# A graph network kernel: source counts moved into later sweeps, edge lists gathered as one array

### What is the reference?

```python
x = layernorm(x + L0(x, edges, edge_weight))   # attention: softmax of q[dst].(k[src]+w*We) over each dst
x = layernorm(x + L1(x, edges, edge_attr_32))  # sum over dst of W2 relu(W1 [x[src], x[dst], attr]), then Wu, relu
x = layernorm(x + L2(x, edges, weight, attr))  # sum over dst of cutoff(weight) * filter(attr) * h[src]
x = layernorm(x + L3(x, src, dst))             # means of feat_in[src] by dst and of feat_out[dst] by src, GRU cell
```

### What was edited?

Counts by source leave the qkv sweep: 25 of them stand in the output sweep and 24 in the layer 1 sweep, one beside every second tile, and the part of the list stage that used them becomes `stage_src_lists` ahead of the layer 1 edge stage. Source, destination and weight are laid out by the host as rows of one array, `edges`, and gathered by 7 indirect transfers instead of 21. The query columns are made within `stage_lists`; the gathers of the first four attention batches are issued there as soon as `gather_i` is there. The cutoff moves into the edge stage of layer 1, and the weights of layer 0 are loaded in the setup stage. The diff, cut:

```diff
             sp.dma_start(c.x[:, 0:N // P, :], t["x"][0:whole, :].rearrange("(t p) f -> p t f", p=P)).then_inc(loaded, 16)
             sp.wait_ge(cleared, 2)
             sp.dma_start(c.x[0:N - whole, N // P, :], t["x"][whole:N, :]).then_inc(loaded, 16)
+            for to, of in first_weights:
+                sp.dma_start(to, of).then_inc(weights, 16)
             sp.wait_ge(loaded, 16 * (len(loads) + 2))
+            sp.wait_ge(weights, 16 * len(first_weights))
...
             act.wait_ge(loaded, 16 * (len(loads) + 2))
-            act.activation(c.src_f, c.src_i, ACT.Copy).then_inc(copied, 1)
             act.activation(c.dst_f, c.dst_i, ACT.Copy).then_inc(copied, 1)
...
+            def query_part(piece):
+                at = slice(piece * PIECE, (piece + 1) * PIECE)
+                done(dve.tensor_tensor(by_we[:, :, :], q_full[:, at, 0:F], over(c.w["we"][:, :], PIECE), ALU.mult))
+                done(dve.tensor_reduce(q_full[:, at, F:QW], by_we[:, :, :].rearrange("p t (h d) -> p t h d", d=D), AX_X, ALU.add))
+
+            def take(name):
+                dve.wait_ge(m, M["turned" + name])
+                for h, (a, b) in enumerate(((0, 512), (512, TILES))):
+                    got = turned[name][:, h, 0:b - a]
+                    if name == "src":
+                        ins = dve.tensor_scalar(c.gather_i[:, a:b], got, float(N - 1), None, ALU.min)
+                    elif name == "dst":
+                        ins = dve.scalar_tensor_tensor(out=c.local_d[:, a:b], in0=bucket_f[:, a:b], scalar=-float(P), in1=got,
+                                                       op0=ALU.mult, op1=ALU.add)
+                    else:
+                        ins = dve.tensor_copy(c.weight[:, a:b], got)
+                    done(ins, f"took{name}")
+
...
             done(dve.tensor_scalar(cols_i[:, :], cols_f[:, :], float(E - 1), None, ALU.min), "columns")
-            dve.wait_ge(m, M["dbucket"])
+            query_part(0)
+            query_part(1)
+            dve.wait_ge(m, M["bucket"])
...
             done(dve.tensor_scalar(c.order_whole, psc[96:97, 64:64 + NB], float(NB - 2), None, ALU.min), "ordered")
 
-
-            tiles_of("s")
-            dve.wait_ge(m, M["sbucket"])
-            for h in range(2):
-                at = slice(h * half, (h + 1) * half)
-                done(dve.tensor_copy(c.bucket_s[:, at], psb[64:65, h, 0:half]))
-            done(dve.tensor_scalar(slot0[:, :], c.ident[0:NB, 0:NB], small["s"][0:NB, 4:5], float(P), ALU.mult, ALU.mult))
-            done(dve.tensor_copy(own[:, :], count["s"][:, :]))
-            done(dve.tensor_tensor(own[:, 1:NB], count["s"][:, 1:NB], count["s"][:, 0:NB - 1], ALU.subtract), "own")
-            dve.wait_ge(m, M["base"])
-            done(dve.tensor_scalar(c.base[:, :], ps[:, 64:64 + NB], -1.0, None, ALU.add))
+            take("src")
...
+            take("dst")
+            take("w")
+            done(dve.tensor_scalar(c.edge0, mask[32:33, :], float(E - 1), None, ALU.min))
+            done(dve.tensor_copy(c.bucket_d, bucket_f[0:1, :]))
+            for piece in range(2, NT // PIECE):
+                query_part(piece)
...
         @block.gpsimd
         def _(pool):
             pool.wait_ge(v, V["columns"])
-            for f, name in enumerate(["src", "dst", "w"]):
-                table = flat[name].rearrange("(e one) -> e one", one=1)
-                for k in range(JC):
-                    to = fields[:, 2, k, :] if name == "w" else fields_i[:, f, k, :]
-                    pool.indirect_dma_start(to, None, table, bass.IndirectOffsetOnAxis(cols_i[:, k:k + 1], 0))\
-                        .then_inc(gathered[f], 16)
+            for k in range(JC):
+                pool.indirect_dma_start(fields_i[:, k, :, :].rearrange("p e f -> p (e f)"), None, c.edges,
+                                        bass.IndirectOffsetOnAxis(cols_i[:, k:k + 1], 0)).then_inc(gathered, 16)
+            pool.wait_ge(v, V["tooksrc"])
+            gather_rows(pool, c, c.kv, c.kv_ring, c.kv_arrived, [], range(R))
 
         @block.sync
...
         def _(act):
+            act.wait_ge(gathered, 16 * JC)
             for f in range(2):
-                act.wait_ge(gathered[f], 16 * JC)
-                act.activation(fields[:, f, :, :], fields_i[:, f, :, :], ACT.Copy).then_inc(floats, 1)
-            act.wait_ge(v, V["sine_arg"])
-            act.activation(mask2, mask, ACT.Sin, scale=3.141592653589793).then_inc(sined, 1)
+                act.activation(fields[:, f, :, :], fields_i[:, :, :, f], ACT.Copy).then_inc(floats, 1)
+            act.activation(fields[:, 2, :, :], fields_i[:, :, :, 2].bitcast(F32), ACT.Copy).then_inc(floats, 1)
...
+def count_bucket(c, dve, key, counts, junk, counted, b):
+
+    if b >= NB:
+        return
+    at_least(dve, counted, b if counts is c.dst_counts or b < NT // 2 else b - NT // 2, None)
+    dve.tensor_scalar(junk, key, c.bounds[:, bass.ds(b, 1)], 0.0, ALU.is_lt, ALU.add, accum_out=counts[:, bass.ds(b, 1)]).then_inc(counted, 1)
...
                     at_least(dve, multiplied, k + 1, tick)
                     vector(dve, k, po[:, q, :]).then_inc(vec, 1)
+                    if beside:
+                        beside(dve, k)
                 staggered(dve, NT, G, [(0, take)])
...
+            def sine(k, i, r):
+                if k == CUT_AT + 5:
+                    act.wait_ge(cut, 4)
+                    act.activation(whole, phase, ACT.Sin, scale=3.141592653589793).then_inc(sined, 1)
...
+                if layer == 1 and CUT_AT <= k < CUT_AT + 4:
+                    cut_off(k - CUT_AT)
+                if layer == 1 and CUT_AT + 8 <= k < CUT_AT + 10:
+                    cut_off(k - CUT_AT - 4)
...
+        weights = []
+        for n in ("wq", "wk", "wv", "wskip", "wo", "we", "gamma", "beta"):
+            of = t["L0_" + n]
+            c.w[n] = ctx.enter_context(nc.sbuf_tensor("l0_" + n, [P, of.shape[1]], F32))
+            weights.append((c.w[n][:, :], of if of.shape[0] > 1 else of.broadcast_to([P, of.shape[1]])))
+        stage_setup(nc, c, t, weights)
+        c.kv_ring = ctx.enter_context(nc.sbuf_tensor("kv_ring", [P, R, U, 2 * F], F32))
+        c.kv_arrived = [c.semaphore(f"kv_arrived{r}") for r in range(R)]
...
-        counted, tick = c.semaphore("counted"), c.semaphore("counted_tick")
+        counted = c.semaphore("counted")
...
-              store=keep, beside=lambda dve: count_edges(c, dve, junk, counted, tick))
-        stage_lists(nc, c, t)
-        piece_stage(nc, c, "query", [
-            ("v", lambda e, at: e.tensor_tensor(by_we[:, at, :], q_full[:, at, 0:F], over(c.w["we"][:, :], PIECE), ALU.mult)),
-            ("v", lambda e, at: e.tensor_reduce(q_full[:, at, F:QW], by_we[:, at, :].rearrange("p t (h d) -> p t h d", d=D), AX_X, ALU.add)),
-        ])
+              store=keep, beside=lambda dve, k: count_bucket(c, dve, c.dst_f, c.dst_counts, junk, counted, k))
+        stage_lists(nc, c, t, q_full)
         stage_attention(nc, c)
-        load_whole(nc, c, arena(c, B2_0, [NT, F]), c.skip, "skip")
+        src_i, src_f = arena(c, QUERY0, [CHUNK], I32), arena(c, B1_0 + NT * F, [CHUNK])
+        load_whole(nc, c, arena(c, B2_0, [NT, F]), c.skip, "skip", also=(src_i, c.src.rearrange("(p n) -> p n", p=P)))
+        c.src_f = src_f
...
+            ("v", lambda e: e.tensor_copy(src_f, src_i)),
         ])
+        src_counted = c.semaphore("src_counted")
         sweep(nc, c, "wo", [(lambda k: at_tile(heads, k), P)], [(None, bias(c, "L0_bo"), 0, F), (0, c.w["wo"][:, :], 0, F)],
-              vector=lambda e, k, po: e.tensor_tensor(at_tile(y, k), po[:, 0:F], at_tile(c.x, k), ALU.add))
+              vector=lambda e, k, po: e.tensor_tensor(at_tile(y, k), po[:, 0:F], at_tile(c.x, k), ALU.add),
+              beside=lambda dve, k: count_bucket(c, dve, src_f, c.src_counts, arena(c, ACC0, [CHUNK]), src_counted, k // 2) if k % 2 == 0 else None)
         norm_stage(nc, c, "norm0", y, heads, small, affine=(c.w["gamma"][:, :], c.w["beta"][:, :]), plus=arena(c, ACC0, [NT, F]))
...
-            sp.wait_ge(loaded, 16)
+            sp.dma_start(*also).then_inc(loaded, 16)
+            sp.wait_ge(loaded, 32)
+
...
+def stage_src_lists(nc, c, before, previous, w_both, b_both):
+
...
+        @block.tensor
+        def _(pe):
+            s = small[0:NB, :]
+            pe.matmul(ps[0:NB, 0:1], c.src_counts[:, :], c.ones[:, 0:1], start=True, stop=True).then_inc(m, 1)
+            pe.matmul(pw[:, 0:F], c.w["w2"][:, :], c.w["wu"][:, :], start=True, stop=True).then_inc(made, 1)
+            pe.matmul(pw[:, F:2 * F], c.w["b2_col"][:, 0:1].broadcast_to([P, P]), c.w["wu"][:, :], start=True, stop=True).then_inc(made, 1)
+            pe.wait_ge(v, ENDS)
+            pe.matmul(ps[0:NB, 1:2], previous[0:NB, 0:NB], s[:, 0:1], start=True, stop=True).then_inc(m, 1)
+            pe.wait_ge(v, TILED)
+            pe.matmul(ps[0:NB, 2:3], before[0:NB, 0:NB], s[:, 3:4], start=True, stop=True).then_inc(m, 1)
+            pe.wait_ge(v, PAST)
```

(83 more changed lines are left out.)

245 lines of the change are left out of this document (112 added, 133 removed).

### What does the profiler show before the change?

One profiled execution on the slowest core, in us unless ns is written; L12 is line 12 of the kernel. 1 busy time (PEld: TensorE's weight loads), 2 busy tenths in 40 slices (PEclk: granted clock), 3 DMA queues, 4 the chain that ended last, 5 costly groups with the idle time before them and its releaser, 6 DMA issues. The chain is left out here.

```text
span 6547.1 us, 91069 instructions
## 1 busy us (share of the span) xinstructions
PE 4018.2 (61%) x20074; PEld 3234.0 (49%) x20074; DVE 3878.2 (59%) x11265; ACT 2734.9 (42%) x6459; POOL 4495.1 (69%) x4599
## 2 busy tenths in 40 slices
PE   4466666643666666678888885344334366666565
PEld 4355655642555555555666564333333356554443
DVE  7777777766788778666666663111111266665554
ACT  2488888832111111135555552111111266654443
POOL 1677777724777777767777775777777766666665
PEclk7688788866888888868888886555555588887776
DMA  3344444432555555632222224223222244441113
GB/s 93 101 133 132 132 133 131 131 50 57 141 138 134 138 137 134 143 60 72 72 72 72 71 72 81 76 77 77 76 76 75 75 127 127 127 117 52 49 49 43
DMA packets 469767, 630.03 MB, mean 96 GB/s; under 512 B 118491, under 2 KB 324970, under 8 KB 469238
## 3 DMA queue, kind: packets, MB, share of 16 engines
q0 software_dynamic: 155776, 345.75, 21.3%
q1 hardware_dynamic: 313463, 278.47, 16.1%
HBM read 485.92 MB, written 141.13 MB: 96 GB/s over the span
## 5 line engine op out<-in xcount | busy, mean ns | idle before, releaser
L712 POOL DMA_INDIRECT gl_ring_f<-table,gather_i x880 | 854.3, 971 | 480.5 <-PE gl_sum_f L2038 250.5
L712 POOL DMA_INDIRECT e_ring<-table,gather_i x880 | 922.0, 1048 | 276.6 <-issue 267.7
L1912 POOL DMA_INDIRECT rows_by_src<-rs_out,key x880 | 867.8, 986 | 320.6 <-issue 261.4
L712 POOL DMA_INDIRECT e_ring<-filter_rows,gather_i x880 | 880.7, 1001 | 301.2 <-issue 267.7
L712 POOL DMA_INDIRECT at_ring<-keys_values,gather_i x880 | 863.3, 981 | 302.1 <-issue 241.9
L1882 PE MATMUL rs_ph<-nodes,rs_hot_t 128*128 x1760 | 448.8, 436 | 683.0 <-ACT rs_out L1899 659.5
L1882 PEld LDWEIGHTS rs_ph<-nodes,rs_hot_t 128*128 128x128 f32 x1760 | 386.6, 324 | 745.6 <-issue 745.5
L1843 DVE TENSOR_SCALAR rs_hot_t<-rs_rows,part 128x512 f32<-128x512 bf16 x220 | 114.4, 521 | 983.4 <-PE rs_ph L1882 967.4
L1390 PE MATMUL e_pa<-e_msg,e_hot 128*128 128x128 f32 x3520 | 582.7, 319 | 150.4 <-DVE e_msg L1563 139.9
L1390 PEld LDWEIGHTS e_pa<-e_msg,e_hot 128*128 128x128 f32 x3520 | 533.0, 232 | 177.1 <-DVE e_msg L1563 166.2
L761 DVE TENSOR_TENSOR arena<-arena,e_pa 128x128 f32 x1760 | 495.6, 282 | 112.9 <-PE e_pa L1390 36.5
(11 more groups left out here) (441 smaller groups left out, 9939.7 us busy)
## 6 DMA issues: line engine op xcount, KB each, us to landing
rows_by_src<-e_filler SPq DMA_DIRECT2D x220, 260.0 KB
gl_ring_r<-rows_by_src SPq DMA_DIRECT2D x220, 260.0 KB
at_rows<-local_rows SPq DMA_DIRECT2D x220, 128.0 KB
e_rows<-local_rows SPq DMA_DIRECT2D x220, 128.0 KB
rs_rows<-local_rows SPq DMA_DIRECT2D x220, 128.0 KB
e_attr<-edge_attr SPq DMA_DIRECT2D x880, 25.0 KB
at_ring<-keys_values,gather_i POOLq DMA_INDIRECT x880
e_ring<-table,gather_i POOLq DMA_INDIRECT x880
```

What stands on the lines that cost most here:

```text
L712: pool.indirect_dma_start(ring[:, r, u, :], None, table, bass.IndirectOffsetOnAxis(index, 0)).then_inc(arrived[r], 16)
L1912: pool.indirect_dma_start(table, bass.IndirectOffsetOnAxis(place, 0), out[:, r, u, :], None, bounds_check=SLOTS - 1, oob_is_err=False).the ...
```

### How fast was the old version?

| | us |
|---|---|
| median of the timed runs | 6553.97 |
| the profiled execution, its own time | 6548.79 |
| its span | 6547.1 |
| qkv sweep: first work, TensorE's end, VectorE's end | 30.4, 94.2, 140.5 |
| list stage: first column gather issued, last one | 155.34, 180.88 |
| query stage | 201.77 to 215.8 |
| first attention gather issued, first attention product on VectorE | 216.76, 235.62 |
| skip table loaded after the attention | 1395.12 to 1409.67 |
| output sweep | 1444.2 to about 1469 |
| layer 1 sweep, then its two small products | 1569 to 1602, to 1605.7 |
| layer 1 edge stage begins | 1607.4 |

### What was expected?

The prediction took the kernel, where the change acts, as a chain of short stages each waiting for the one before. Savings of 75 us (44, 6, 25) against 39 us coming back gave 36 us faster, 6518 us, range 6495 to 6545.

### Faster or slower?

Change in run time: -0.25%.

The changed kernel takes 6539.75 us (median of 19 runs, 6535.7 to 6550.85) against 6558.78 us for the kernel before in the same comparison (19 runs, 6546.47 to 6569.82). The ratio is 0.9975, with a 95% interval of 0.9968 to 0.9982: about 16 us faster (12 to 21), where 36 had been forecast.

What follows compares the result with a forecast made beforehand.

Steps and rivals of the forecast that it cites:

- The list stage starts about 97 instead of 141, and the weights loaded in the setup save 6 more: Qkv sweep and setup: fewer VectorE counts save 44 us, and weight loads riding behind the node load another 6 us.
- The attention prelude starts 50 us after the list stage's start, not 75: List and query stages: 7 gather issues instead of 21 bring gather_i after about 27 us, not 41; 25 us saved.
- The early gathers are worth nothing more: Attention start: no further gain, since the first product waits 19 us for VectorE's own prelude.
- The output sweep and the layer 1 sweep lose 18 and 10 us: Later sweeps: two tiles with a count need about 1.7 us of VectorE, against 0.89 and 1.24; some 18 and 10 us lost.
- The source lists cost 6 us, load and cast 2 to 3: Source list stage: about 6 us over the two small products it takes in; source load and cast 2 to 3 us.
- The sum: Whole kernel: 75 us saved against 39 us coming back, so 36 us faster.
- the cutoff in layer 1: Layer 1: the cutoff moved there costs about 2 us.
- The rival: Whole kernel: 30 to 40 us more and an unchanged pace of the attention's start give 6570 us; chance of slower 0.04.
- the lower clock in both sweeps: Output and layer 1 sweeps: TensorE, held back by counts, stays at the lower clock; part of 30 to 40 us more.
- the sine's table swaps: Layer 1: the moved sine's table swaps disturb the layer; part of 30 to 40 us more.
- extra VectorE steps: Layer 1: six added VectorE steps disturb the layer; part of 30 to 40 us more.

### Why was the prediction right in direction and more than twice too large?

The kernel became about 16 us faster, where 36 had been forecast. The main cause of the gain is that 49 counts by source left the qkv sweep, where VectorE had held up everything, for two later sweeps: with them put back beside that sweep the kernel took 6552.88 us, a ratio to the kernel before of 1.0004 (0.9994 to 1.0014) against 0.9975, so about 19 us over the changed kernel. That run understates the move, since its counts alternated between destination and source and went at 1.00 us each, not at the 1.12 of the kernel before; in the old order 98 counts take 11.9 us more, so the move is worth about 31 us, an estimate. The main cause of the miss is that GpSimd's indirect gathers, which pace the attention and layers 1 and 2, are dearer in the changed kernel: their median went from 944 to 946 ns to 953 to 955, their busy time by 8.6, 15.6 and 6.9 us.

- "The list stage starts about 97 instead of 141, and the weights loaded in the setup save 6 more": right. It starts at 90.48 instead of 141.03, 50.5 us sooner; 50 was forecast, the two terms together.
- "The attention prelude starts 50 us after the list stage's start, not 75": 56.0, so 19.1 us instead of 25. VectorE is done at 141.9, 51 us in, but the early gathers hold the stage open to 143.4. With them moved back to the attention, it begins at 142.2.
- "The early gathers are worth nothing more": right. With them issued in the attention instead, the ratio to the kernel before is 0.9976 (0.9966 to 0.9986; 0.9975, 0.9968 to 0.9982, with them), and the last attention gather starts at 1281.4 us instead of 1281.6. The four us by which they hold up the stage and what they save cancel out.
- "The output sweep and the layer 1 sweep lose 18 and 10 us": right in kind, too high. VectorE does set their pace now, at 1.40 us for two tiles and a count, not 1.7, for 12.2 and 2.6 us. Behind a tile's step a count holds VectorE for 1.00 us, not for the 1.12 of counts that wait for each other, and a tile's own step costs 0.20 us back to back, less than its 0.29 us as the trace shows one alone.
- "The source lists cost 6 us, load and cast 2 to 3": 9.7 and about 1.5 (what the stretch from the skip table's load to the end of the output sweep grew by beyond the sweep's 12.2).
- The sum has no term for the gathers of the attention and of layers 1 and 2, and puts the cutoff in layer 1 at 2 us: this is the step that failed. The gathers took 31.1 us more of GpSimd's time, and the moved cutoff brought table loads that cost 5.7 us. Up to layer 1's first gather the kernel was 40.7 us ahead (38 by the forecast without those 2 us). At layer 2's last it was 12.6 ahead. Of the 28.1 us, 15.5 went within layer 1's gathers, 5.7 at its end and 6.9 within layer 2's. The attention's dearer gathers are in the 40.7 already: its stretch from the first product to the last gather is 4.5 us longer. That 40.7 came so near 38 is in part luck: the sweeps cost 13 us less than forecast, and against that stood 6 us less from the attention's prelude, 4 more for the source lists and the attention's own loss.
- The rival, 6570 us by the lower clock in both sweeps, by the sine's table swaps and extra VectorE steps in layer 1, and by an attention that starts no sooner, was real in one part. The granted clock of the sweeps was 0.91 and 0.89, not 0.5. The table swaps happened, 24 loads of 1283 ns each on ScalarE, and cost 5.7 us: with one line that sets the table of logarithm and exponential again behind the sine, layer 1's end took 43.0 us as before. The extra VectorE steps show no cost: with the cutoff back in the list stage layer 1's gathers were busy for 936.8 us, against 937.6. The attention began 69.7 us sooner, and the rival had no dearer gathers either.

The Trainium skill's "ScalarE: Activation LUTs", section "What ACT_TABLE_LOAD costs", gives about 1283 ns for a load and some 1380 ns of draining with it; the trace has the same 1283, and no run here shows the second part by itself. By the section "Table sets: the hidden batching unit" of that page, functions should be grouped by set; the run with the added line agrees, with 24 loads gone and 5.7 us of layer 1's end back in its trace. In this kernel the loads were hidden wherever gathers set the pace, and cost time only behind the last of them. Of the whole kernel's time that run, at a ratio of 0.9970 (0.9958 to 0.9983), can't be told from the changed kernel's 0.9975.

Why the gathers are dearer is not settled. Taken back out of the changed kernel one at a time, these did not take it away: the counts' place, the table loads, the early gathers, the one array of edges, and the cutoff together with the ring of buffers. The one array put into the kernel before did not bring it about. The weights loaded in the setup, together with a spare tile of the size of the source counts, gave medians of 947 to 949 ns, a part of the rise at most, and layer 1's gathers were busy for 917.7 us there, no more than the 922.0 before. It isn't the chip: on one chip the medians were 944 and 946 with one array in the kernel before, and 957 and 958 with three in the changed one; on another 947 to 949 with the setup alone and 953 to 955 without cutoff and ring. It is there from the first indirect gather of the kernel on: that one took 2.26 us in every variant of the changed kernel, 1.16 us in those of the kernel before, and the list gathers right behind it have medians of 953 to 955 against 944 to 947. So it isn't caused only by what runs beside the gathers in layers 1 and 2. What was left untried is the lists by source as a stage of their own, the query columns within the list stage, any two of the parts together, and a program that differs from the kernel before in its instructions' number or order alone.

The parts of the change don't add up. The weights of layer 0 loaded in the setup stage, that alone, made the kernel before 14 us faster (6553.38 us, ratio 0.9979, 0.9970 to 0.9989), where its trace shows 5.3 us at the start of the counts; where the other 9 came from is open. The parts also depend on each other: one array in place of three is worth nothing in the kernel before (ratio 1.0007, 0.9997 to 1.0016), since VectorE's lists by source hide the 21 gathers, and 14 us in the changed one, where it doesn't (with three arrays again that took 6566.26 us, ratio 0.9997, 0.9987 to 1.0007).

### What carries over to other kernels?

A long kernel whose stages run at the pace of one engine multiplies any change in its commonest instruction (10 ns on 880 gathers is 9 us a stage), so after a change compare the lowest and the median time of that instruction in the stages that weren't touched before explaining the rest. When an activation of another table set is moved into a loop, look for table loads behind it, and set the loop's table again after it. Work moved to a later sweep is paid there at its engine's back-to-back rate, which is read from rows without idle time. Where many like steps wait for each other one by one, look at the gap between them before moving them: here two chains of counts in turn would have closed it, 0.12 us at each of 98 steps.

### What did the runs show of the hardware?

The same indirect gather, of the same shape and the same list, took 940 ns at the least (median 944) in one program and 952 (median 958) in another on the same chip, over the 880 of layer 1. It isn't so in every stage: layer 3's gathers by `gather_i` had medians of 944 and 945 before and after, and the indirect writes of 128 rows by `key` went from 982 to 979, a little the other way. A gather's time on GpSimd thus differs here from program to program, and from stage to stage within one, with the transfer the same. VectorE's element-wise step on 128x128 takes 0.29 us alone, but two of them behind each other hold the engine for 0.40 us until the next count starts. A count of 1.08 us on 128x832 lets the next step start 1.00 us after its own start if that step need not wait for it, and 1.12 if it must.
